# Routing weights by broadcast DMA instead of pick matmuls, with order lists for the expert tile and new attention orders

**Profile.** One profiled execution on the slowest core, in us unless ns is written; L12 is line 12 of the kernel. 1 busy time (PEld: TensorE's weight loads), 2 busy tenths in 40 slices (PEclk: granted clock), 3 DMA queues, 4 the chain that ended last, 5 costly groups with the idle time before them and its releaser, 6 DMA issues.

```text
span 1073.9 us, 20814 instructions
## 1 busy us (share of the span) xinstructions
PE 1023.5 (95%) x5556; PEld 860.8 (80%) x5556; DVE 801.8 (75%) x2027; ACT 653.3 (61%) x1330; POOL 564.9 (53%) x636
## 2 busy tenths in 40 slices
PE   5999999999999999999999999988999999999997
PEld 4888888888888888888888888767877777777886
DVE  6787886778777687787777877868687677777664
ACT  2676675566767467676556766656565565556554
POOL 3655554555555455555355555426655555555654
PEclk9999999999999999999999999999999999999999
DMA  7100000000000000000000000000000000000000
GB/s 247 40 1 0 0 0 1 1 0 0 0 0 0 0 0 0 0 0 0 0 1 1 0 0 0 21 1 1 4 7 11 1 10 10 0 10 2 10 11 11
DMA packets 12902, 10.75 MB, mean 10 GB/s; under 512 B 2080, under 2 KB 11968, under 8 KB 12480
## 3 DMA queue, kind: packets, MB, share of 16 engines
q1 hardware_dynamic: 12864, 10.30, 3.1%
HBM read 8.20 MB, written 2.10 MB: 10 GB/s over the span
## 4 chain that ended last, share of the span: by engine, by line
PE 68%; DVE 14%; issue 7%; POOL 7%; ACT 2%; DVEq 1%; POOLq 0%; DMA 0%; SPq 0%; ACTq 0%
PE mixed L344 18%; PE turned L1255 11%; PE scores L344 9%; PE turned L344 7%; PE project L344 5%; POOL probs L439 5%; PE scores L1245 5%; PE scores L1247 5%; PE scores L1246 4%; DVE probs L609 3%; DVE probs L930 2%; DVE pT_hl L620 2%; PE scores L1415 2%; POOL pT_hl L538 1%; DVE probs L934 1%
## 5 line engine op out<-in xcount | busy, mean ns | idle before, releaser
L1023 ACT ACTIVATE pT_hl<-turned 128x512 fp32r<-128x512 f32 (+3 forms) x384 | 187.1, 488 | 162.1 <-PE turned L1255 148.7
L620 DVE TENSOR_TENSOR pT_hl<-turned,pT_hl 128x512 fp32r<-128x512 f32 (+3 forms) x384 | 212.8, 556 | 80.2 <-ACT pT_hl L1023 77.1
L344 PE MATMUL mixed<-pT_hl,v_hl 128*128 128x512 f32 (+3 forms) x1152 | 269.1, 358 | 0.5 <-DVE pT_hl L620 0.4
L538 POOL TENSOR_TENSOR pT_hl<-probs,pT_hl 128x512 fp32r<-128x512 f32 x136 | 176.0, 1295 | 147.1 <-ACT pT_hl L1134 146.8
L439 POOL TENSOR_SCALAR probs<-probs,rtotal 128x512 f32<-128x512 f32 (+7 forms) x256 | 190.0, 752 | 82.2 <-DVE rtotal L614 82.1
L1255 PE MATMUL turned<-eye,probs 128*128 128x128 f32 x1152 | 186.7, 275 | 16.8 <-POOL probs L439 15.0
L344 PEld LDWEIGHTS mixed<-pT_hl,v_hl 128*128 128x128 f32 x1152 | 186.3, 190 | 20.2 <-DVE pT_hl L620 0.7
L1255 PEld LDWEIGHTS turned<-eye,probs 128*128 128x128 f32 x1152 | 140.3, 141 | 56.8 <-issue 25.8
L1015 ACT ACTIVATE probs<-probs,nmax 128x512 f32<-128x512 f32 (+6 forms) x224 | 160.6, 717 | 30.8 <-DVE nmax L609 27.4
L609 DVE CUSTOM_DVE_ANT_0 probs<-scores,mask_row 128x512 f32<-128x512 f32 (+6 forms) x224 | 152.6, 684 | 17.3 <-PE scores L1247 14.3
L930 DVE SCALAR_TENSOR_TENSOR probs<-scores,b,probs 128x512 f32<-128x512 f32 x128 | 95.8, 748 | 81.7 <-PE scores L344 70.9
(11 more groups left out here) (148 smaller groups left out, 1429.4 us busy)
## 6 DMA issues: line engine op xcount, KB each, us to landing
out_dram<-x SPq DMA_DIRECT2D x8, 256.0 KB, 2.3
x<-in_L_attn_x_dram SPq DMA_DIRECT2D x3, 512.0 KB, 7.6
w<-in_L_ffn_Wg_dram SPq DMA_DIRECT2D x1, 1024.0 KB, 6.6
w<-in_L_ffn_Wu_dram SPq DMA_DIRECT2D x1, 1024.0 KB, 7.0
w<-in_L_ffn_Wd_dram SPq DMA_DIRECT2D x1, 1024.0 KB, 4.8
x<-in_L_attn_x_dram SPq DMA_DIRECT2D x2, 256.0 KB, 3.3
peT<-in_pe_dram SPq DMA_DIRECT2D x1, 512.0 KB, 3.9
w<-in_L_attn_Wo_dram SPq DMA_DIRECT2D x1, 512.0 KB, 6.4
```

The lines of the kernel that those rows point to most:

```text
L344: mm = pe.matmul(to, left[a], right[c], start=first and n == 0, stop=last and n == 2)
L538: pool.tensor_tensor(act_hl[:, LO, z, :], hf[:, r, :], f32(act_hl[:, HI, z, :]), ALU.subtract)\
L620: dve.tensor_tensor(pT_hl[:, LO, s % RING, at], turned[s % 2][:, at], f32(pT_hl[:, HI, s % RING, at]), ALU.subtract).then_inc(p_split, 1)
L1023: act.activation(pT_hl[:, HI, s % RING, at], turned[s % 2][:, at], ACT.Copy).then_inc(p_high, 1)
```

**Starting point.**

| what | us |
|---|---|
| median of 3 runs | 1077.75 (1075.74 to 1080.69) |
| profiled execution, its own time | 1075.74 |
| its span in the profile | 1073.9 |
| TensorE matmuls busy | 1023.5 (95%) |
| VectorE busy | 801.8 (75%) |
| ScalarE busy | 653.3 (61%) |
| GpSimd busy | 564.9 (53%) |
| TensorE busy in the stretch 850 to 900 us (expert stage) | 47.76 of 50 |
| VectorE busy in the same stretch | 37.54 of 50 |
| TensorE busy in the stretch 100 to 200 us (attention) | 97.76 of 100 |
| TensorE busy in the stretch 0 to 50 us | 38.04 of 50 |

**Computes.**

```python
h = layernorm(x) * (1 + ca) + sa
q = (h @ Wq + bq) as 8 heads of 128;  k, v = h @ Wkv + bkv   # one key/value head
q, k = q + pe, k + pe
probs = softmax(causal(q @ k.T / sqrt(128)))                 # 1024 x 1024 per head
x = x + ga * (concat_heads(probs @ v) @ Wo)
h = layernorm(x) * (1 + cb) + sb
aff = sigmoid(h @ Wr + br)                                   # 32 experts
top_v, top_i = top_k(aff, 8);  w_full[t, top_i] = top_v / (sum(top_v) + 1e-9)
shared = (silu(h @ Wg_s + bg_s) * (h @ Wu_s + bu_s)) @ Wd_s + bd_s
down_e = (silu(h @ Wg[e] + bg[e]) * (h @ Wu[e] + bu[e])) @ Wd[e] + bd[e]   # inner size 64
x = x + gb * (shared + sum_e w_full[:, e] * down_e)
```

**Change tried.** The pick matmuls are gone. The transposed weights (now three copies of 32 experts instead of four) are copied from PSUM to a row buffer on 32 partitions, stored to a buffer in device memory, and read back by broadcast DMAs: in four groups of four expert pairs, each two transfers that write one expert's row to 64 partitions. VectorE multiplies silu(gate) by the spread weights first, and then multiplies by up plus its bias; silu goes to the PSUM banks that held the picked weights. Buffers of the attention that are free by then hold the spread weights, one buffer for a group, refilled for the next tile once its four weighings are done. The expert tile is written as one order list per engine, in which gate and up are apart; layer-norm statistics run one tile earlier. The order lists of the attention (a head, a tail, the first) are new ones with the same operations; waits on the split of h are added where an order needs them. The rest of the change (the loops over the lists on the other engines, the other attention lists) is left out below.

```diff
-PE_B = [("score", 3), ("apply", 3), ("score", 2), ("turn", 4), ("score", 1), ("turn", 5), ("project", 1),
-        ("score", 0), ("turn", 6), ("apply", 4), ("turn", 7), ("apply", 5), ("turn", 8), ("apply", 6), ("turn", 9),
-        ("score", 7), ("apply", 7), ("turn", 10), ("turn", 11), ("apply", 8), ("apply", 9)]
+PE_B = [("score", 3), ("apply", 3), ("score", 2), ("turn", 4), ("score", 1), ("turn", 5), ("score", 0),
+        ("project", 1), ("turn", 6), ("apply", 4), ("turn", 7), ("apply", 5), ("apply", 6), ("turn", 8), ("turn", 9),
+        ("apply", 7), ("score", 7), ("turn", 10), ("apply", 8), ("turn", 11), ("apply", 9)]
...
-ACT_B = [("out", 0), ("exp", 3), ("high", 4), ("high", 5), ("exp", 2), ("high", 6), ("exp", 1), ("high", 7),
-         ("high", 8), ("exp", 0), ("high", 9), ("high", 10), ("high", 11)]
+ACT_B = [("out", 0), ("high", 4), ("exp", 3), ("high", 5), ("high", 6), ("exp", 2), ("high", 7), ("high", 8),
+         ("exp", 1), ("exp", 0), ("high", 9), ("high", 10), ("high", 11)]
 
 POOL_A = [("weights", 0), ("query", 0), ("norm", 7), ("norm", 6), ("norm", 5), ("norm", 4)]
-POOL_B = [("query", 1), ("norm", 3), ("norm", 2), ("norm", 1), ("norm", 0)]
+POOL_B = [("norm", 3), ("query", 1), ("norm", 2), ("norm", 1), ("norm", 0)]
...
+PE_TILE = [("gate", 4), ("up", 4), ("down", 1), ("gate", 5), ("gate", 6), ("down", 2), ("up", 5), ("down", 3),
+           ("up", 6), ("x2", 0), ("gate", 7), ("down", 4), ("up", 7), ("gate", 8), ("down", 5), ("logits", 0),
+           ("up", 8), ("gate", 9), ("up", 9), ("down", 6), ("gate", 10), ("up", 10), ("gate", 11), ("down", 7),
+           ("up", 11), ("gate", 12), ("down", 8), ("down", 9), ("up", 12), ("gate", 13), ("up", 13), ("weights", 0),
+           ("gate", 14), ("up", 14), ("down", 10), ("gate", 15), ("up", 15), ("down", 11), ("gate", 16), ("down", 12),
+           ("up", 16), ("gate", 0), ("up", 0), ("gate", 1), ("down", 13), ("up", 1), ("down", 14), ("gate", 2),
+           ("down", 15), ("down", 16), ("up", 2), ("gate", 3), ("up", 3), ("down", 0), ("out", 0)]
+DVE_TILE = [("gate", 0), ("hidden", 4), ("norm", 0), ("weigh", 5), ("norm", 1), ("hidden", 5), ("weigh", 6),
+            ("hidden", 6), ("weigh", 7), ("hidden", 7), ("br", 0), ("top", 0), ("weigh", 8), ("hidden", 8),
+            ("weigh", 9), ("choose", 0), ("hidden", 9), ("weigh", 10), ("hidden", 10), ("weigh", 11), ("invert", 0),
+            ("hidden", 11), ("weigh", 12), ("share", 0), ("hidden", 12), ("weigh", 13), ("share", 1), ("hidden", 13),
+            ("weigh", 14), ("hidden", 14), ("weigh", 15), ("hidden", 15), ("stats", 0), ("hidden", 16), ("weight", 0),
+            ("weigh", 0), ("hidden", 0), ("weigh", 1), ("hidden", 1), ("weigh", 2), ("hidden", 2), ("weigh", 3),
+            ("hidden", 3), ("weigh", 4), ("out", 0)]
...
-        bd3 = sb("bd3", [P, P])
-        bd_hhl = sb("bd_hhl", [P, P], F32R)
+        bd3 = sb("bd3", [3 * EXPERTS, P])
+        bd_hhl = sb("bd_hhl", [3 * EXPERTS, P], F32R)
...
-        gs = probs[:, 0:2 * HALF].rearrange("p (r t) -> p r t", r=2)
-        prod = probs[:, 2 * HALF:4 * HALF].rearrange("p (r t) -> p r t", r=2)
+        gs_last = probs[:, 0:HALF]
+        weighed_gs = probs[:, 2 * HALF:4 * HALF].rearrange("p (r t) -> p r t", r=2)
         hf = probs[:, 4 * HALF:6 * HALF].rearrange("p (r t) -> p r t", r=2)
-        weight4 = probs[:, 6 * HALF:8 * HALF].rearrange("p (k n) -> p k n", k=BLOCKS)
+        weight3 = probs[:, 6 * HALF:6 * HALF + BLOCKS * 3 * EXPERTS].rearrange("p (k n) -> p k n", k=BLOCKS)
...
-        weightT = v_hl[:, 0, :].rearrange("p (r t) -> p r t", r=2)
-        pick_raw = [wq[0:2 * EXPERTS, :, :], pick_late[0:2 * EXPERTS, :, :]]
-        pick = qT_hl[:, :, :].rearrange("p a (u n) -> p (a u) n", n=P)
+        weightT = v_hl[0:3 * EXPERTS, 0, :].rearrange("p (r t) -> p r t", r=2)
+        w_row = wq[0:EXPERTS, :, :].rearrange("p (r h) d -> p r (h d)", r=2)
+        w_dram = nc.dram_tensor("w_rows", [BATCH * TILES, EXPERTS, HALF], F32)
+        spread = [kT_hl[:, :, :].bitcast(F32).rearrange("p a (r t) -> p (a r) t", r=2),
+                  qT_hl[:, :, :].bitcast(F32).rearrange("p a (r t) -> p (a r) t", r=2),
+                  wo_hl[:, :, :, :].bitcast(F32).rearrange("p a (r h) d -> p (a r) (h d)", r=2),
+                  arena[:, 6 * UNITS * P:6 * UNITS * P + GROUP * HALF].bitcast(F32)
+                  .rearrange("p (k t) -> p k t", k=GROUP)]
...
-        weight_ps = [scores[1][:, 0:HALF], scores[1][:, HALF:]]
+        gs_ps = [scores[1][:, 0:HALF], scores[1][:, HALF:]]
...
-            sp.wait_ge(wq_split, BATCH * HEADS)
-            sp.wait_ge(q_split, CREDIT + BATCH * HEADS * 2)
-            for k in range(2):
-                sp.dma_start(pick_raw[k], pick_in[:, k * HEADS:(k + 1) * HEADS, :]).then_inc(pick_loaded, 16)
             od = out.rearrange("b (n p) e -> p (b n) e", p=P)
-            with sp.Fori(0, BATCH * TILES) as t:
+
+            def spread_weights(t):
+
+                sp.wait_ge(row_done, t + 1)
+                sp.dma_start(w_dram[t], w_row[:, t % 2, :]).then_inc(w_stored, 16)
+                sp.wait_ge(w_stored, 16 * (t + 1))
+                halves = w_dram[t].rearrange("(p c) t -> c p t", c=2)
+                for j in range(PAIRS // GROUP):
+                    if t > 0:
+                        sp.wait_ge(weighed, PAIRS * (t - 1) + GROUP * (j + 1))
+                    elif j == 0:
+                        sp.wait_ge(score_mm, BLOCKS * BATCH * HEADS)
+                    elif j == 2:
+                        sp.wait_ge(y_mm, 2 * BATCH)
+                    for c in range(2):
+                        rows = halves[c:c + 1, GROUP * j:GROUP * (j + 1), :].broadcast_to([INNER, GROUP, HALF])
+                        sp.dma_start(spread[j][INNER * c:INNER * (c + 1), :, :], rows).then_inc(spread_in[j], 16)
+
+            def store(t):
                 sp.wait_ge(out_done, t + 1)
-                sp.dma_start(od[:, bass.ds(t * 4, 4), :], x[:, bass.ds(t * 4, 4), :]).then_inc(stored, 16)
+                sp.dma_start(od[:, t * 4:t * 4 + 4, :], x[:, t * 4:t * 4 + 4, :]).then_inc(stored, 16)
+
+            spread_weights(0)
+            for t in range(1, BATCH * TILES):
+                spread_weights(t)
+                store(t - 1)
+            store(BATCH * TILES - 1)
...
+            def weigh_gate(t, p, r):
+
+                j = p // GROUP
+                if p % GROUP == 0:
+                    dve.wait_ge(spread_in[j], 32 * (t + 1))
+                if p == 0 and not is_first(t):
+                    dve.wait_ge(hidden, t * UNITS - 1)
+                dve.wait_ge(silu_done, t * UNITS + p + 1)
+                dve.tensor_tensor(weighed_gs[:, r, :], gs_ps[r], spread[j][:, p % GROUP, :], ALU.mult)\
+                    .then_inc(weighed, 1)
+
             def hidden_of(t, p, r):
                 g = t * UNITS + p
 
-                dve.wait_ge(silu_done, g + 1)
                 dve.wait_ge(up_mm, g + 1)
+                dve.wait_ge(act_split, CREDIT + g - 1)
                 if p == PAIRS:
-                    dve.wait_ge(act_split, CREDIT + g - 1)
-                    dve.scalar_tensor_tensor(hf[:, r, :], up_ps[r], b2[:, 1, p:p + 1], gs[:, r, :], ALU.add, ALU.mult)\
-                        .then_inc(hidden, 1)
-                    return
-                dve.scalar_tensor_tensor(prod[:, r, :], up_ps[r], b2[:, 1, p:p + 1], gs[:, r, :], ALU.add, ALU.mult)\
-                    .then_inc(prod_done, 1)
-                dve.wait_ge(act_split, CREDIT + g - 1)
-                dve.wait_ge(prod_done, t * PAIRS + p + 1)
-                dve.tensor_tensor(hf[:, r, :], prod[:, r, :], weight_ps[r], ALU.mult).then_inc(hidden, 1)
+                    dve.wait_ge(silu_done, g + 1)
+                else:
+                    dve.wait_ge(weighed, t * PAIRS + p + 1)
+                gate = gs_last if p == PAIRS else weighed_gs[:, r, :]
+                dve.scalar_tensor_tensor(hf[:, r, :], up_ps[r], b2[:, 1, p:p + 1], gate, ALU.add, ALU.mult)\
+                    .then_inc(hidden, 1)
...
                 act.wait_ge(weight_turned, t + 1)
-                act.activation(weightT[:, r, :], bank[:, :], ACT.Copy).then_inc(weight_high, 1)
+                if not isinstance(t, int) or t > 1:
+                    act.wait_ge(w_stored, 16 * (t - 1))
+                act.activation(w_row[:, r, :], bank[0:EXPERTS, :], ACT.Copy).then_inc(row_done, 1)
+                act.activation(weightT[:, r, :], bank[0:3 * EXPERTS, :], ACT.Copy).then_inc(weight_high, 1)
...
             def silu(t, p, r):
                 g = t * UNITS + p
                 if p >= 2 or not is_first(t):
-                    act.wait_ge(hidden, g - 1)
+                    act.wait_ge(weighed, t * PAIRS + max(p - 1, 0))
                 act.wait_ge(gate_mm, g + 1)
-                act.activation(gs[:, r, :], gate_ps[r][:], ACT.Silu, bias=b2[:, 0, p:p + 1]).then_inc(silu_done, 1)
+                to = gs_last if p == PAIRS else gs_ps[r]
```

(220 more changed lines are left out.)

134 lines of the change are left out of this document (55 added, 79 removed).

**After the run.** The edit saved 3.6% of the run time.

| | us |
|---|---|
| before, median | 1077.73 (1075.74 to 1080.69) |
| after, median of 4 | 1039.35 (1038.18 to 1040.02) |
| ratio | 0.964, 95% interval 0.9619 to 0.9661 |
| span of the profiled execution, before and after | 1073.9 and 1038.0 |

The account below looks back on a forecast made before the run. The prediction took TensorE to bound the expert stage. From 1077.75 us it subtracted 27 for picks, added 3 for stalls and 4 for the first tile, and subtracted 5 for attention orders: 1053 us, range 1040 to 1067.

Parts of the forecast that it names:

- The pick matmuls: Expert stage: removing 128 matmuls of 0.23 us takes 29.4 us off TensorE's path, counted as 27 because VectorE paces the first tile.
- The new attention orders: Attention: TensorE waits 15.0 us in all for normalised probabilities; the new orders may win some back, counted as 5 us.
- The first tile: First expert tile: only some 4 us of matmuls lie in between to cover the DMA path, so 4 us more.
- Stalls at the later tiles: From the second tile on: 18 triples, 12.6 us, about cover the DMA path; 3 us added for stalls.
- the slow outcome that the prediction feared: Each spread 6 us late at seven tiles, plus 10 us of new attention waits: about 1100 us; slower given 0.05.
- The step that failed: Expert stage: TensorE is the limit, its chain nearly all matmuls; a unit costs three 0.70 us triples and one 0.23 us pick.

**Why the prediction fell short.**

The forecast was 1053 us, range 1040 to 1067; the kernel took 1039.35. Of the 38.4 us gained, the removed pick matmuls are worth 21.3, the new expert tile another 14 by waits that it no longer has, the new attention orders 4.2, and the first tile takes some 3 back. The prediction had no term for the 14.

**The pick matmuls, counted with 27 us, are worth 21.3.** These matmuls, one for each pair of experts, spread the routing weights over the partitions; 128 of them at 0.23 us are 29.4 us of TensorE's chain. With a matmul of the same load put back in front of each up triple the changed kernel took 1060.7 us instead of 1039.35. The term was oversized: once the picks are gone, TensorE is close enough to VectorE, GpSimd and the routing that about 1 us a tile turns into waits for the normalised h, the hidden product and its low part (6.9, 5.3 and 3.0 us in all, on the weight loads).

**The new attention orders, counted with 5 us, are worth 4.2.** With the old attention lists the changed kernel took 1043.57 us. That the 15 us of TensorE's waits for normalised probabilities would not all come back was right: the weight loads of the transposes waited 22.3 us before, and after the change those of the product with v wait 19.0 us and those of the transposes 6.3, for the low part.

**The first tile, counted with 4 us, costs 3.1, but not in the way that was argued: that the number is near is luck.** The prediction had TensorE wait for the path by DMA behind some 4 us of matmuls. With the old attention lists in the changed kernel, the first down bias starts 3.1 us later than before the change. But in front of it TensorE waited 1.73 us for ScalarE's last attention output (1.26 before) and 3.02 us for VectorE's split of the first expert weights (1.76 before). By the order of their rows, ScalarE now has the row copy ahead of the one and VectorE the earlier statistics ahead of the other. The granted clock fell to 0.59 with these waits (1.00 before the change), and five triples took 6.2 us instead of 3.5. The row copy, store and first spread take 9.7 us, and the first hidden product was done at 724.17 us, just before the up product that needs it started, at 724.38. At full clock TensorE would have come there at about 721.7 us (an estimate: five triples of 0.70 us from 718.22 us on) and waited some 2.5 us for it. The slow clock and the spread lie over each other, and no run parts them.

**Stalls at the later tiles, counted with 3 us, cost some 1.5.** Without any spread after the first tile the kernel took 1037.64 us instead of 1039.35, and seven tiles took 1.4 us less. The argument was that 18 triples, 12.6 us, cover the path of some 12 us from the row copy to the first hidden product. That holds barely (at the second tile the up product behind it waited 0.21 us), and it holds only because of the lists. With the tile in the order of the old loops, 13 triples lie there, and the kernel took 1089.44 us, slower than with picks. With the routing moved earlier in that order, so that 19 triples lie there, it took 1048.73 us. So the slow outcome that the prediction feared, a spread late at each tile, is real, and the order of the lists decides it; its own terms for that case add up to 1107 us rather than about 1100.

**The step that failed: the expert tile's lists were priced only by what they might add.** The sum took the expert stage of before, whose tiles were written as loops over the units, to be bound by TensorE without gaps, since the chain is nearly all its matmuls, and gave the new tile no gain but the picks. In fact a tile took 43.71 us before, for some 41.7 us of matmuls: 2.0 us were lost in each to waits on the normalised h, on the routing weights and on hidden products. With the pick load put back, the changed kernel runs a tile in 41.69 us; on the weight loads its waits for h are 0.8 us in all instead of 9.7, and those at the transposes of the routing weights are gone (4.4 before). Over seven tiles that is 14 us. The forecast was off by 13.7; the two are so near partly by chance, since the picks brought 5.7 us less than counted, the terms for stalls and for the first tile were somewhat too high, and the executions differ by some 2 us. The profile before had it: the stretch from 850 to 900 us shows TensorE busy for 47.76 of 50 us, and its list of waits has 7.0 us for the normalised h and 3.2 us for the weights.

**What made those 2.0 us is settled in part.** The gain is neither the removal of the picks nor the attention, since it stays with the pick load put back and lies in the steady tiles. Asking for h and the weights one unit later in the old loops wins only 2.4 us in all (1075.9 us), because the routing is one chain up to the next tile's first gate, and the wait moves along it. The changed kernel starts that chain earlier (statistics a tile ahead), needs the split weights later (at the first down product instead of the first gate), weighs the gate before the up product is there, and mixes gates ahead of ups. Without picks, the last of these is worth up to 9.4 us: with gate, up and down in the old order and the routing early enough to hide the spread, the kernel took 1048.73 us. The earlier statistics probably shorten the waits for h: they are 0.8 to 6.9 us in every run that has them, against 9.7. But no run left the statistics where they were, and how the features share the 14 us stays open.

The account by the profiled spans: with the pick load back, 0.9 us are won ahead of the first bias matmul (727.2 instead of 728.1 us, with the attention's gain and the first tile's loss in it) and 14.2 us in seven tiles, and 0.5 us are lost behind the last one; 21.3 us more go with the pick load. Together that is 35.9 us. The medians differ by 2.5 us more, since the profiled execution of before was its fastest and that of after a little above its median.

**What to carry to other kernels.**

A rate at which an engine could run and the rate at which it does run should both be worked out for a repeated tile before a change to its order is priced: here 43.7 us stood against 41.7 us of matmuls. Moving an operand from a matmul to a DMA pays when as much other work lies between its producer and its consumer as store, load and the operations around them take (12 to 15 us here); if the order does not provide it, the stall and the slower clock behind it can cost more than the matmuls saved. A wait that disappears from an engine's list may come back on its weight loads; the length of a repeated piece decides, not the list.

**What the runs showed of the hardware.**

A spread of 4 MB for each tile beside full use of the compute engines cost the steady tiles some 1.5 us in all. While the 16 DMA engines were fully busy with the spread they moved 205 to 221 GB/s; the plain loads at the start of the same execution moved 335 (window, busy time by engine, clock, DMA share, GB/s):

```profile
4.00:20.00 16.00, 10.16 (x38) 8.49 (x38) 8.81 (x41) 3.22 (x5) 4.58 (x7) 1.00 1.06 335
```

Whether the broadcast, the transfers to 64 partitions or the work of the other engines makes the difference was not tried. The Trainium skill, page "DMA: Bandwidth & Descriptors", section "Bandwidth", has 425 GB/s for a load of 16 MB that GpSimd issues; the plain loads here, which SyncE issues in smaller pieces, stayed below that with 335, and the spread came to half of it.

A stall of TensorE of 5 us was followed by 5 us at 0.56 of the clock, most of it the lower of its two levels (1.2 of 2.4 GHz), with a triple listed at 1.65 instead of 0.86 us. The Trainium skill, page "TensorE: Matmul & The Clock Gate", part 1, says that the default state is throttled and that activity releases the throttle; the trace agrees with its 0.56 after the stall and 1.00 in the 37 us behind it. At the first tile of the changed kernel idle times of 1.73 and 3.02 us were followed by a clock of 0.59, while those of 1.26 and 1.76 us in the kernel before left it at 1.00.
